# A decoder block on one core: the layer stage's constants, rotary tables and first four weight chunks loaded and built at the beginning of cross attention

### What does this kernel compute?

```python
x = x + recurrence(_layernorm(x))
x = x + cross_attention(ctx, _layernorm(x), mask)
y = _layernorm(x)                             # enters the six layers
for i in range(6):                            # DEPTH
    qkv = shift_tokens(y) @ Wqkv[i]           # 128 x 3072
    q, k, v = split into 16 heads of 64
    q = l2norm(q) * q_scale[i];  k = l2norm(k) * k_scale[i]
    q = q * cos * scale + rotate_half(q) * sin * scale
    k = k * cos / scale + rotate_half(k) * sin / scale
    y = local_attention(q, k, v, window=32) @ Wo[i] + y
    y = feed_forward(shift_tokens(y)) + y
x = x + y
```

### What does the change do?

The stage buffer of the weights, the scales, the rotary base and tables, both `kT` buffers, the small constants, `x_shifted` and the window mask now belong to an object `held` that is made before the first stage and lives to the end. Their loads and their making are issued in the block of cross attention: SyncE, which had nothing there, and GpSimd ahead of its first product. The layer stage keeps the four memsets of `v_windows`; each waits for the one before, and only TensorE waits for them, before its first product with the values. The tables of layers 1 to 5 are made as before.

```diff
-MADE = 19
+MADE = 15
...
+def load_layer_start(sp, held, ap):
+
+    sp.dma_start(held.base[:, :, :, :, :], ap["rotary"].rearrange("q s (t p) d -> p q s t d", p=P)).then_inc(held.const, 16)
+    load_scales(sp, held, ap, 0)
+    for c in range(STAGE):
+        load_qkv_chunk(sp, held, ap, 0, c)
...
+def make_tables(nc, held):
+
+    for q in range(2):
+        for s in range(2):
+            sc = held.scales[:, q, s, :].unsqueeze(1).broadcast_to([P, NT, DH])
+            nc.gpsimd.tensor_tensor(held.tab[:, q, s, :, :], held.base[:, q, s, :, :], sc, ALU.mult).then_inc(held.tabs.sem, 1)
...
+def make_layer_start(nc, pool, held):
...
+    do(nc.gpsimd.memset(held.c15[:, :], 1.5))
+    do(nc.gpsimd.memset(held.lnh[:, :], -0.5))
+
+    do(nc.gpsimd.memset(held.xs[:, :], 0.0))
+    for p in range(2):
+        do(nc.gpsimd.memset(held.kT[p][:, :, 0:W], 0.0))
+    maskb = held.maskb
+    do(nc.gpsimd.memset(maskb[:, :, :], 0.0))
+    for w in range(QW):
...
+    do(nc.gpsimd.memset(maskb[0:W, 0, 0:W], NEG))
+    assert c.n == MADE
+    pool.wait_ge(held.const, 16)
+    pool.wait_ge(held.sdma.sem, held.sdma.at(0, 16 * 6))
+    make_tables(nc, held)
...
         @block.sync
         def _(sp):
-            sp.dma_start(base[:, :, :, :, :], ap["rotary"].rearrange("q s (t p) d -> p q s t d", p=P)).then_inc(const, 16)
...
-            load_first_chunks(0)
-            load_scales(0)
             load_last_chunks(0)
...
         @block.gpsimd
         def _(pool):
...
             for p in range(2):
-                do(nc.gpsimd.memset(kT[p][:, :, 0:W], 0.0))
                 for a in range(2):
-                    do(nc.gpsimd.memset(vw[p][64 * a:64 * a + W, 0, :], 0.0))
...
+                    nc.gpsimd.memset(vw[p][64 * a:64 * a + W, 0, :], 0.0).then_inc(v_cleared, 1)
+                    pool.wait_ge(v_cleared, 2 * p + a + 1)
...
                     pe.wait_ge(v_spread[0].sem, v_spread[0].at(u, 16 * 16))
+                    if u == 0 and t == 0:
+                        pe.wait_ge(v_cleared, 4)
...
-def cross_attention(nc, sb, sem, ap, bank, bufs, XR, TG):
+def cross_attention(nc, sb, sem, ap, bank, bufs, XR, TG, held):
...
     with nc.Block() as block:
+
+        @block.sync
+        def _(sp):
+            load_layer_start(sp, held, ap)
...
         @block.gpsimd
         def _(pool):
+            make_layer_start(nc, pool, held)
             for b in range(B):
                 pool.wait_ge(inved.sem, inved.at(b, 1))
...
+        held = Held(sb, sem)
```

More of the change, by code:

```diff
@@ L102, in rsqrt, with __init__ @@
         chain.link(dve, nc.vector.scalar_tensor_tensor(y, t, 1.5, y, ALU.add, ALU.mult))
-def layer_stage(nc, sb, bank, ident, identb, passed, sem, ap, XT):
-    wst = sb("w_stage", [P, STAGE, CH])
+class Held:
+    def __init__(self, sb, sem):
+        self.wst = sb("w_stage", [P, STAGE, CH])
+        self.scales = sb("qk_scales", [P, 2, 2, DH])
+        self.base = sb("rotary_base", [P, 2, 2, NT, DH])
+        self.tab = sb("rotary_tables", [P, 2, 2, NT, DH])
+        self.kT = [sb(f"kT{p}", [P, G, W + T]) for p in range(2)]
+        self.c15 = sb("three_halves", [P, 2 * H])
+        self.lnh = sb("minus_half_ln", [P, NT])
+        self.xs = sb("x_shifted", [P, 1 + T])
+        self.maskb = sb("window_mask", [P, NT, DH], BF16)
+        self.const, self.made = sem("consts_loaded"), sem("consts_made")
+        self.wdma = [Count(sem(f"wqkv_chunk_loaded{c}"), 16) for c in range(NCH)]
+        self.sdma = Count(sem("qk_scales_loaded"), 16 * 6)
+        self.tabs = Count(sem("rotary_tables_made"), 4)
@@ new lines, in load_qkv_chunk, with load_scales @@
+def load_qkv_chunk(sp, held, ap, l, c):
+    dst = held.wst[:, c % STAGE, :]
+    if c < 4:
+        src = ap["Wqkv"][l, :, c * CH:(c + 1) * CH]
+    else:
+        src = ap["Wqkv"][l, :, 2 * INNER:].rearrange("k (g a d) -> k a g d", a=2, d=DH)[:, c - 4, :, :]
+        dst = dst.rearrange("k (g d) -> k g d", d=DH)
+    sp.dma_start(dst, src).then_inc(held.wdma[c].sem, 16)
+def load_scales(sp, held, ap, l):
+    for q, name in enumerate(("q_scale", "k_scale")):
+        row = ap[name][l].rearrange("(a n) -> a n", a=1)
+        sp.dma_start(held.scales[:, q, 0, :], row.broadcast_to([P, DH])).then_inc(held.sdma.sem, 16)
+        for a in range(2):
+            half = row[:, (1 - a) * 32:(2 - a) * 32]
+            sp.dma_start(held.scales[:, q, 1, a * 32:a * 32 + 32], half.broadcast_to([P, DH // 2])).then_inc(held.sdma.sem, 16)
@@ new lines, in make_layer_start, with do @@
+def make_layer_start(nc, pool, held):
+    c = Chain(held.made)
+    c.begin(0)
+    def do(ins):
+        c.link(pool, ins)
+    do(nc.gpsimd.memset(held.c15[:, :], 1.5))
[6 more added lines that the diff above has]
+    for w in range(QW):
+        rows = maskb[W * w:W * w + W, :, :]
+        do(nc.gpsimd.affine_select(out=rows, in_=rows, compare_op=ALU.is_ge, fill=NEG, base=0,
+                                   pattern=[[0, NT], [1, 2 * W]], channel_multiplier=-1))
+        do(nc.gpsimd.affine_select(out=rows, in_=rows, compare_op=ALU.is_ge, fill=NEG, base=W,
+                                   pattern=[[0, NT], [-1, 2 * W]], channel_multiplier=1))
+    do(nc.gpsimd.memset(maskb[0:W, 0, 0:W], NEG))
[3 more added lines that the diff above has]
+    make_tables(nc, held)
@@ L111, in layer_stage @@
+def layer_stage(nc, sb, bank, ident, identb, passed, sem, ap, XT, held):
+    wst, scales, tab, kT = held.wst, held.scales, held.tab, held.kT
+    c15, lnh, xs, maskb = held.c15, held.lnh, held.xs, held.maskb
     wh = sb("w_hi", [P, NCH, CH], F32R)
@@ L118, in layer_stage @@
     par_b2 = sb("b2_col", [P, 1])
-    scales = sb("qk_scales", [P, 2, 2, DH])
-    base = sb("rotary_base", [P, 2, 2, NT, DH])
-    tab = sb("rotary_tables", [P, 2, 2, NT, DH])
     xh = [sb(f"xs_hi{p}", [P, T], F32R) for p in range(2)]
@@ L131, in layer_stage @@
     nx = sb("minus_half_x", [P, 2 * H])
-    c15 = sb("three_halves", [P, 2 * H])
     qT = [sb(f"qT{p}", [P, G, T]) for p in range(2)]
-    kT = [sb(f"kT{p}", [P, G, W + T]) for p in range(2)]
     vn = sb("v_tokens", [P, NT, 2, CH])
@@ L142, in layer_stage @@
     oT = [sb(f"oT{p}", [P, G, T]) for p in range(2)]
-    xs = sb("x_shifted", [P, 1 + T])
     st = sb("ln_stats", [P, NT, 6])
@@ L146, in layer_stage @@
     rv = sb("ln_rstd", [P, NT, 2])
-    lnh = sb("minus_half_ln", [P, NT])
     xn = sb("x_norm", [P, NT, D])
@@ L150, in layer_stage @@
     act_ = sb("ffn_hidden", [P, len(FK), T])
-    maskb = sb("window_mask", [P, NT, DH], BF16)
     Dk, C, A, Bk, E = bank[0:2], bank[2], bank[3:5], bank[5:7], bank[7]
@@ L157, in cnt @@
         return Count(sem(name), per)
-    const = sem("consts_loaded")
-    made = sem("consts_made")
-    wdma = [cnt(f"wqkv_chunk_loaded{c}", 16) for c in range(NCH)]
+    made, wdma, sdma, tabs = held.made, held.wdma, held.sdma, held.tabs
+    v_cleared = sem("v_windows_cleared")
     whi = cnt("wqkv_hi", NCH)
@@ L165, in layer_stage @@
     fdma = cnt("ffn_weights_loaded", 16 * 10)
-    sdma = cnt("qk_scales_loaded", 16 * 6)
-    tabs = cnt("rotary_tables_made", 4)
     xs_hi = cnt("xs_hi_made", 1)
@@ L208, in layer_stage @@
     fin = cnt("layer_out", 2)
-    wq_d, wo_d, w1_d, w2_d = ap["Wqkv"], ap["Wo"], ap["W1"], ap["W2"]
-    qs_d = [ap["q_scale"], ap["k_scale"]]
+    wo_d, w1_d, w2_d = ap["Wo"], ap["W1"], ap["W2"]
     U1, L1 = KEEP, SHIFT
@@ L283, in load_first_chunks @@
                 for c in range(STAGE):
-                    load_qkv_chunk(l, c)
+                    load_qkv_chunk(sp, held, ap, l, c)
             def load_last_chunks(l):
@@ L329, in _ @@
                             load_first_chunks(l + 1)
-                            load_scales(l + 1)
+                            sp.wait_ge(tabs.sem, tabs.at(l + 1, 0))
+                            load_scales(sp, held, ap, l + 1)
                     if j == B - 1 and l + 1 < L:
@@ L336, in _ @@
         def _(pool):
[L338 to L347, removed]
             for p in range(2):
-                do(nc.gpsimd.memset(kT[p][:, :, 0:W], 0.0))
                 for a in range(2):
-                    do(nc.gpsimd.memset(vw[p][64 * a:64 * a + W, 0, :], 0.0))
[L353 to L364, removed]
-            def tables(l):
[L368 to L373, removed]
+                    nc.gpsimd.memset(vw[p][64 * a:64 * a + W, 0, :], 0.0).then_inc(v_cleared, 1)
+                    pool.wait_ge(v_cleared, 2 * p + a + 1)
+            def tables(l):
+                if l:
+                    pool.wait_ge(sdma.sem, sdma.at(l, 16 * 6))
+                    pool.wait_ge(rot.sem, rot.at(l * B, 0))
+                    make_tables(nc, held)
             def add(u, f):
@@ L1740, in decoder_block @@
                 with ExitStack() as p2:
-                    cross_attention(nc, sb_in(p2), sem, ap, bank, bufs, XR, TG)
+                    cross_attention(nc, sb_in(p2), sem, ap, bank, bufs, XR, TG, held)
                 with ExitStack() as p2:
@@ L1744, in decoder_block @@
         with ExitStack() as part:
```

(2 more changed lines are left out.)

### Where does the old version spend its time?

How to read it: one execution, slowest core, us unless ns; L and a number is a source line. 1 busy time by engine, 2 the same in 40 slices (tenths; PEclk the granted TensorE clock), 3 DMA queues, 4 the chain that set the end, 5 groups by cost and what they waited for, 6 DMA issues and landing times. The chain is left out here.

```text
span 2035.8 us, 80053 instructions
## 1 busy us (share of the span) xinstructions
PE 1791.7 (88%) x32939; PEld 1336.4 (66%) x32939; DVE 1632.6 (80%) x3093; ACT 1141.5 (56%) x1991; POOL 1326.3 (65%) x2376
## 2 busy tenths in 40 slices
PE   1418894689999999989999999999999999999995
PEld 0204663467777777767777677777777776777773
DVE  4273655688898889898888988889888989888863
ACT  0401333456666666666666666666666675666652
POOL 0110001788877877878787878787878787878750
PEclk9755998799999999999999999999999999999997
DMA  3000001232222332222322224222232222322210
GB/s 93 11 0 0 1 1 31 62 102 70 60 67 63 84 83 62 64 68 70 96 64 62 66 62 110 62 67 66 60 98 73 62 67 58 76 69 67 62 46 21
DMA packets 117748, 122.73 MB, mean 60 GB/s; under 512 B 51880, under 2 KB 67336, under 8 KB 117256
## 3 DMA queue, kind: packets, MB, share of 16 engines
q1 hardware_dynamic: 117384, 117.60, 23.1%
HBM read 22.07 MB, written 1.05 MB: 11 GB/s over the span
## 5 line engine op out<-in xcount | busy, mean ns | idle before, releaser
L378 POOL TENSOR_TENSOR rotated<-times_cos,times_sin 128x512 f32<-128x512 f32 x384 | 489.4, 1280 | 53.8 <-DVE times_sin L828 53.4
L386 POOL TENSOR_TENSOR rotated<-rotated,inv_norm 128x512 f32<-128x512 f32 x384 | 395.1, 1045 | 7.5
L825 DVE TENSOR_TENSOR times_cos<-bank,rotary_tables 128x512 f32<-128x512 f32 x384 | 261.3, 680 | 135.6 <-ACT squares L459 88.6
L605 PE MATMUL bank<-w_hi,xs_hi 128*128 128x512 f32 x576 | 286.5, 497 | 41.6 <-DVE xs_lo L814 20.0
L459 ACT ACTIVATE squares<-bank 128x512 f32<-128x512 f32 x384 | 229.3, 597 | 147.9 <-PE bank L607 142.9
L828 DVE TENSOR_TENSOR times_sin<-bank,rotary_tables 128x512 f32<-128x512 f32 x384 | 261.1, 680 | 0.0
L830 DVE TENSOR_REDUCE sum_squares<-squares 128x8 f32<-128x512 f32 x384 | 259.4, 675 | 0.0
L614 PE MATMUL bank<-ident,rotated 128*128 128x128 f32 x1536 | 242.5, 281 | 6.0 <-ACT qT L477 0.8
L477 ACT ACTIVATE qT<-bank 128x512 f32<-128x512 f32 x192 | 114.8, 598 | 225.9 <-PE bank L614 225.9
L606 PE MATMUL bank<-w_lo,xs_hi 128*128 128x512 f32 x576 | 230.1, 399 | 0.0
L607 PE MATMUL bank<-w_hi,xs_lo 128*128 128x512 f32 x576 | 229.7, 399 | 0.0
(11 more groups left out here) (259 smaller groups left out, 3566.0 us busy)
## 6 DMA issues: line engine op xcount, KB each, us to landing
v_windows<-v_tokens SPq DMA_DIRECT2D x1440, 64.0 KB
w_stage<-in_Wqkv_dram SPq DMA_DIRECT2D x36, 256.0 KB, 3.5
w_o<-in_Wo_dram SPq DMA_DIRECT2D x6, 512.0 KB, 4.3
ctx_tok<-in_ctx_dram SPq DMA_DIRECT2D x8, 256.0 KB, 7.2
w<-in_W_dram SPq DMA_DIRECT2D x6, 341.0 KB
x_tok<-in_x_dram SPq DMA_DIRECT2D x8, 128.0 KB, 2.5
mrow<-in_mask_dram SPq DMA_DIRECT2D x1, 1024.0 KB, 6.5
out_dram<-y_tok SPq DMA_DIRECT2D x8, 128.0 KB, 1.8
```

The costliest lines, as they stand in the source:

```text
L378: nc.gpsimd.tensor_tensor(U[:, f // 4, f % 4, :], tc[:, f % 2, :], ts[:, f % 2, :], ALU.add).then_inc(added.sem, 1)
L386: nc.gpsimd.tensor_tensor(v, v, r, ALU.mult).then_inc(scaled.sem, 1)
L605: nc.tensor.matmul(out, xh[u % 2][:, tok], wh[:, c, :], start=True, stop=False)
L825: nc.vector.tensor_tensor(tc[:, f % 2, :].rearrange("p (h d) -> p h d", d=DH), Dk[k % 2][:, :].rearrange("p (h d) -> p h d", d=DH), cos, A ...
```

### How fast was the old version?

| what | value |
|---|---|
| median of three runs | 2037.47 us |
| time of the profiled execution | 2037.56 us |
| its span in the trace | 2035.8 us |
| busy in the span: PE / DVE / ACT / POOL | 1791.7 / 1632.6 / 1141.5 / 1326.3 us |
| last instruction of the second norm ends | 345.13 us |
| first instruction of GpSimd and SyncE in the layer stage | 345.40 and 345.39 us |
| first matmul of the layer stage | 358.28 us |
| DMA in the span | 122.73 MB, mean 60 GB/s |

### What happened to the run time?

Run time stayed within half a per cent, down by 0.4%.

| | median | runs | against before |
|---|---|---|---|
| before | 2037.61 us | 10, 2032.98 to 2042.57 | |
| after | 2029.51 us | 10, 2025.52 to 2034.45 | ratio 0.996, 95% interval 0.9945 to 0.9975 |

The change gains 8.1 us by the medians; the interval of the ratio is 5.1 to 11.2 us. The profiled execution took 2030.41 us, its span is 2028.6 us.

The account below looks back on a forecast made before the run. The prediction took a chain at the start of the layer stage, no engine's load, as the bound: 7.69 + 1.16 = 8.85 us, with 0.5 for the clock 9.3 us, so 2037.5 - 9.3 = 2028.2 us, range 2023.0 to 2032.5.

Parts of the forecast that it names:

- ScalarE's wait for the constants: Start of the layer stage: ScalarE no longer waits for GpSimd's memsets and mask selects, 7.69 us removed.
- The wait for the rotary tables: Start of the layer stage: xs_lo no longer waits for the tables after the low parts end, another 1.16 us removed.
- low parts that run with no table multiply beside them: Start of the layer stage: VectorE's low parts may run faster by at most 0.57 us; GpSimd's four memsets may cancel it.
- The moved work costs nothing in cross attention: Cross attention: about 10 us of GpSimd's work and 1.3 MB of loads fit its 117.36 us idle; nothing counted.
- The strongest rival: Start of cross attention: moved GpSimd work holds VectorE up through shared SBUF, gives back 9.8 us; 2038.0 us or above.
- The rest moves forward one for one: Layer stage after its start: the rest should simply move forward.
- The clock, counted at 0.5 us: TensorE at the layer stage's start: less idle time may bring the clock back earlier, 0 to 2 us, counted 0.5.

### Why was the prediction right, and its one term that was not found?

The main cause of the measured outcome is the chain at the start of the layer stage: the first matmul comes 4.03 us after the last write of the norm ahead of it, where it came 13.15 us after it, and the 8.1 us measured at the end (5.1 to 11.2) agree with these 9.12 us. In between stand ScalarE's four high parts of the weights (`w_hi`), VectorE's four low parts (`w_lo`), and `xs_lo`, the low part of the activations, whose end releases the first matmul.

- **ScalarE's wait for the constants (GpSimd's 19 memsets and mask selects), forecast 7.69 us.** Right. From the norm's last write to the first high part of the weights it was 7.96 us and is 0.36 us, 7.60 us less, with GpSimd's constants made one stage earlier.
- **The wait for the rotary tables, forecast 1.16 us, and up to 0.57 us from low parts that run with no table multiply beside them.** Right. From the first high part to `xs_lo` it was 4.66 us and is 3.16 us, 1.50 us less; the four low parts took 2.76 us before and 2.50 us after. The forecast feared that the four memsets of `v_windows`, left on GpSimd at this place, would take that back; they didn't.
- **The moved work costs nothing in cross attention.** Right. The forecast put it at 7.69 + 2.15 = 9.8 us of GpSimd; it is 5.3 + 1.69 = 7.0 us, since 7.69 us also held the four memsets that stayed. With the constants made three times over there, which keeps GpSimd at them for another 10.6 us, the kernel took 2029.63 us, as fast as with the change, and cross attention with the norm behind it took 154.49 us, as before. The strongest rival, VectorE held up one for one by GpSimd's work through the SBUF (2038 us or above), is out.
- **The rest moves forward one for one.** Right within what can be measured. With the constants made four times over at the old place the first matmul came 21.93 us later and the kernel took 2059.54 us, a ratio of 1.0099 (1.0072 to 1.0125), 14.7 to 25.5 us.
- **The clock, counted at 0.5 us.** This is the step that failed. The forecast took it that a shorter idle time brings TensorE's full clock back earlier in the work. The stretches of 27 us from the first matmul, of the kernel before and then of the kernel after (us, then busy us and instructions of PE, PEld, DVE, ACT and POOL, then the granted clock, DMA share and GB/s):

```profile
358.28:385.28 27.00, 16.42 (x43) 10.08 (x44) 16.98 (x27) 8.78 (x16) 17.66 (x27) 0.69 0.16 39
```

```profile
345.97:372.97 27.00, 17.63 (x43) 11.02 (x44) 16.93 (x27) 8.73 (x16) 17.67 (x27) 0.56 0.21 50
```

The mean granted clock after is lower, 0.56 and not 0.69, and still both kernels do the same in these 27 us: 43 matmuls, 27 VectorE, 16 ScalarE and 27 GpSimd instructions. Two units later (a unit is one batch in one layer) the lead is unchanged: 12.3 us at the first `xs_lo`, 12.2 us at the third. The clock came back no earlier: at 12.5 us from the first matmul in the trace of before, at 14.9 us in that of after. And in these first 27 us an earlier return would have bought nothing: with the constants alone moved it came at 3.4 us, and the second `xs_lo` followed 27.0 us after the first, as in both of these traces.

A little later the traces part. At the fifth `xs_lo`, in the kernel before, the kernel after, and the kernel before with its constants made four times over:

```profile
481.42 0.41 DVE L814 TENSOR_TENSOR xs_lo<-x_layers,xs_hi 128x256 fp32r<-128x256 f32 x1
```

```profile
470.88 0.42 DVE L844 TENSOR_TENSOR xs_lo<-x_layers,xs_hi 128x256 fp32r<-128x256 f32 x1
```

```profile
506.90 0.42 DVE L816 TENSOR_TENSOR xs_lo<-x_layers,xs_hi 128x256 fp32r<-128x256 f32 x1
```

From the first `xs_lo` that is 123.7, 125.4 and 125.4 us: the lead of the trace of after has shrunk by 1.75 us. It is not the change that does this, since from the first matmul on the third kernel has the code of the kernel before and is as late. What the late traces share is a clock that came back 14.5 to 14.9 us after the first matmul (124.9 us in a third one, with the moved constants made three times over); in the others, where it came back after 3.4 to 12.5 us, the fifth `xs_lo` followed after 123.6 to 124.1 us. That fits the clock as the cause, but no run sets the clock by itself. Nor does the return follow the gap in front of the first matmul, as the forecast had it: gaps of 4.0, 4.0, 11.6, 12.2, 13.2 and 35.1 us were followed by a return after 14.9, 14.7, 7.2, 3.4, 12.5 and 14.5 us. What sets it isn't shown.

The sum of 9.3 us lies closer to the 9.12 us at the first matmul than its terms do: it held 0.5 us for the clock, which was not found, and nothing for the low parts, which gave 0.26 us.

The gain belongs to no single part of the change. Against 2039.65 us of before in the same comparison, with the constants alone moved the kernel took 2038.57 us (ratio 0.9995, 0.9982 to 1.0008) and the first matmul gained 0.96 us; with the loads and tables alone moved it took 2036.88 us (0.9992, 0.9977 to 1.0007) and gained 1.59 us. The forecast added 7.69 and 1.16 us for the whole change, which is right for the pair and would have been wrong for the constants alone: with only these gone, ScalarE waited 5.26 us for the first chunk of weights, and `xs_lo` 2.89 us for the tables, waits that had been hidden behind the longest one.

The two profiles seem to say that less of the gain arrives; the other traces put this down to the scatter of executions. From the first matmul to the end, the traced execution of before took 1677.5 us and that of after 1682.6 us, which would eat 5.1 us of the gain. But with the same code in that stage, and only the work in cross attention tripled, it was 1679.0 us; with the constants four times over, where the stage from the first matmul on is that of before, it was 1681.7 us. The 1.75 us by the fifth `xs_lo` are part of these 5.1 us; the rest arose later and was not traced to a cause. Ahead of the layer stage the kernel after was 3.2 us early: 1.5 us of this arose before cross attention, where the change issues nothing, and 1.7 us between there and the second norm, where the granted clock of the first 13 us was 0.70 in this trace and 0.50 in that of before. With the constants tripled it was 0.51 again, and the length again 154.49 us; with the constants alone moved it was 0.69, and the length 152.9 us. So the length goes with the clock and not with the work moved there. Why one execution gets its clock back earlier than another stays open. The Trainium skill, page "TensorE: Matmul & The Clock Gate", section "Part 1: The HAM clock gate (the "warmup" mystery)", says of the number of slow matmuls that "it's run-variable"; these traces agree: ahead of cross attention, where both kernels have the same code, the full clock came back at 179.7 us for a short while in the trace of before and not until 197.0 us in that of after.

### What carries over to other kernels?

When a stage starts late, list every chain that its first instruction joins (constants, each load, what is made from the loads) with the time at which each would end alone; the wait that the profile names is only the one that ends last, and taking it away alone was worth 0.96 us here where the profile showed 7.96 us. Move all of them, into a stage in which the engine and the queue that they need are idle. And compare two profiles from a common event near the change, such as the last write of the stage ahead: the spans differed by 7.2 us and the positions of the first matmul by 12.3 us, where the change is worth 9.1 us.

### What did the runs show of the hardware?

VectorE's subtraction of two operands in SBUF (the low parts of the weights) and GpSimd's multiply for the rotary tables, which also reads SBUF, slow each other. The four subtractions took 2.50 us with only memsets of GpSimd beside them, 2.76 us when the four multiplies began during them, and 3.06 us when the multiplies ran beside them from the start. A single one took 0.69 us with GpSimd idle, 0.68 to 0.69 us beside memsets, and up to 0.95 us beside a multiply. The four multiplies took 1.69 us alone, 2.15 and 2.60 us beside the subtractions. The Trainium skill, page "SBUF — State Buffer", section "SBUF: two separate sides", says that a VectorE operation with two SBUF inputs is held up "only against a GpSimd op that reads SBUF"; the trace agrees, with no more than 0.69 us for one subtraction beside memsets, as alone. In cross attention the moved multiplies meet a VectorE operation whose one input is a bank of PSUM, and neither is longer. In the kernel after:

```profile
199.00 1.69 POOL L158 TENSOR_TENSOR rotary_tables<-rotary_base,qk_scales 128x128 f32<-128x128 f32 x4 [4.28 <-DMA qk_scales<-in_k_scale_dram]
199.80 2.48 DVE L1612 TENSOR_REDUCE neg_max<-bank 128x2 f32<-128x512 f32 x4 [2.05 <-PE bank L1474]
```

```profile
203.55 2.48 DVE L1612 TENSOR_REDUCE neg_max<-bank 128x2 f32<-128x512 f32 x4 [0.49 <-PE bank L1474]
```

The multiplies take 1.69 us, as alone, and the four maxima (`neg_max`) 2.48 us with 0.9 us of overlap with them and 2.48 us without.

The mean granted clock of a stretch is by itself no measure of what it costs: 27 us at 0.56 and 27 us at 0.69 held the same instructions on every engine. TensorE was busy for 17.63 and 16.42 us of them; in the trace of before 10.1 us of its idle time ended with one of VectorE's products (`times_sin`).
